# Nesting an edge stage's questions for further groups of slots

## The edit

For the further groups (k from 2 on) the question for k + 1 is placed inside the body that runs when the answer for k is yes. On POOL that is `n > k` alone. On DVE the outer question is `nn > k`, and `n > k` stands inside it ahead of `weigh`; on PE `nn > k` holds `encode` and, inside, `n > k` and `collect`. For PE's k = 2 both questions stay side by side, with the projection between them, and the nesting begins at 3. In the last tile, which has no next one, `n > k` alone is nested. What runs for a yes keeps its order. The form needs nn to be at least n in every tile; the tiles are sorted by number of edges.

```diff
--- before.py
+++ after.py
@@ -787,10 +787,14 @@
                                     gate(pool, rec_turned, 2 * t, passed)
                                     gate(pool, hd_used, t, passed)
                                 fetch_tile(t + 1, 1 - b)
-                            for k in range(2, GMAX):
+                            def further(k):
                                 with pool.If(n > k):
                                     for s in range(GS * k, GS * k + GS):
                                         gather(b, s)
+                                    if k + 1 < GMAX:
+                                        further(k + 1)
+
+                            further(2)
 
                         gate(pool, staged, 1, passed)
                         fetch_tile(0, 0)
@@ -867,14 +871,28 @@
                             after(pe, oo_ready, t)
                             for k in range(2):
                                 collect(b, k, before)
-                            for k in range(2, GMAX):
-                                if not is_last(t):
+
+                            def further(k):
+                                if is_last(t):
+                                    with pe.If(n > k):
+                                        collect(b, k, before)
+                                        if k + 1 < GMAX:
+                                            further(k + 1)
+                                else:
                                     with pe.If(nn > k):
                                         encode(1 - b, k, upto)
-                                if k == 2:
-                                    project(t)
-                                with pe.If(n > k):
-                                    collect(b, k, before)
+                                        with pe.If(n > k):
+                                            collect(b, k, before)
+                                        if k + 1 < GMAX:
+                                            further(k + 1)
+
+                            if not is_last(t):
+                                with pe.If(nn > 2):
+                                    encode(1 - b, 2, upto)
+                            project(t)
+                            with pe.If(n > 2):
+                                collect(b, 2, before)
+                            further(3)
                             if not is_at(t, 0):
                                 sums(t - 1, 1 - b, P)
 
@@ -1024,12 +1042,22 @@
                             ch.run(v.reciprocal(rl[:], rl[:]))
                             if not is_last(t):
                                 score(1 - b, 1, upto)
-                            for k in range(2, GMAX):
-                                with v.If(n > k):
-                                    weigh(b, k, before)
-                                if not is_last(t):
+
+                            def further(k):
+                                if is_last(t):
+                                    with v.If(n > k):
+                                        weigh(b, k, before)
+                                        if k + 1 < GMAX:
+                                            further(k + 1)
+                                else:
                                     with v.If(nn > k):
+                                        with v.If(n > k):
+                                            weigh(b, k, before)
                                         score(1 - b, k, upto)
+                                        if k + 1 < GMAX:
+                                            further(k + 1)
+
+                            further(2)
                             ch.end()
                             if is_last(t):
                                 finish(t, b, upto)
```

## The computation

```python
h = (x @ W.T).reshape(n, H, D)
h_src, h_dst = h[src], h[dst]
alpha = einsum('ehd,hd->eh', h_src, a_src) + einsum('ehd,hd->eh', h_dst, a_dst)
enc = relu(edge_attr @ edge_W.T + edge_b).reshape(-1, H, D)
alpha = leaky_relu(alpha + sum(enc * h_dst, axis=-1), 0.2)
attn = segment_softmax(alpha, dst)
out = segment_sum(h_src * attn[..., None], dst) + bias
```

## The kernel as it stood

| | us |
|---|---|
| median of three runs | 3300.74 (3295.55 to 3308.47) |
| the profiled execution | 3275.94 |
| its span, first to last instruction | 3274.2 |
| busy in the span: PE, PEld, DVE, ACT, POOL | 2143.4, 1611.7, 1500.5, 595.3, 1252.5 |

### One profiled run, no edit

One profiled execution on the slowest core, in us unless ns is written; L12 is line 12 of the kernel. 1 busy time (PEld: TensorE's weight loads), 2 busy tenths in 40 slices (PEclk: granted clock), 3 DMA queues, 4 the chain that ended last, 5 costly groups with the idle time before them and its releaser, 6 DMA issues. The chain is left out here.

```text
span 3274.2 us, 35308 instructions
## 1 busy us (share of the span) xinstructions
PE 2143.4 (65%) x8703; PEld 1611.7 (49%) x8704; DVE 1500.5 (46%) x3029; ACT 595.3 (18%) x1505; POOL 1252.5 (38%) x1251
## 2 busy tenths in 40 slices
PE   6792655565555655655555645465539999999996
PEld 3562333343333433433333433344427888888885
DVE  5507656655655555555555554545542122121211
ACT  3540111111111111111111100022212222222221
POOL 4100544454444544555544545315551211212121
PEclk7895676776777777777777767776659999999998
DMA  7320333333333332333333323243332322223224
GB/s 245 137 79 11 107 97 87 83 97 85 90 88 87 88 90 82 88 87 91 88 87 84 89 80 85 66 133 113 113 132 36 74 46 62 60 37 62 62 35 102
DMA packets 159743, 283.78 MB, mean 87 GB/s; under 512 B 29162, under 2 KB 118228, under 8 KB 158868
## 3 DMA queue, kind: packets, MB, share of 16 engines
q0 software_dynamic: 71312, 179.36, 22.0%
q1 hardware_dynamic: 80012, 83.93, 8.2%
q10 hardware_dynamic: 8312, 19.39, 1.7%
HBM read 214.44 MB, written 74.53 MB: 88 GB/s over the span
## 5 line engine op out<-in xcount | busy, mean ns | idle before, releaser
L769 POOL DMA_INDIRECT hbuf<-table,recb x847 | 805.1, 951 | 527.3 <-issue 511.8
L826 PE MATMUL psum<-msg,ident 128*128 128x256 f32 x1840 | 590.5, 484 | 454.0 <-DVE msg L985 453.0
L826 PEld LDWEIGHTS psum<-msg,ident 128*128 128x128 f32 x1840 | 450.9, 250 | 600.6 <-DVE msg L985 489.1
L974 DVE SCALAR_TENSOR_TENSOR prod<-psum,hd 128x1024 f32<-128x1024 f32 x230 | 281.4, 1223 | 563.4 <-DMA srci<-in_src 373.2
L1385 POOL DMA_INDIRECT acc<-yo,id_now x104 | 161.4, 1552 | 635.9 <-DVE yo L1658 608.7
L1448 PE MATMUL psum<-f_xT,fw 128*128 128x256 f32 x1664 | 379.1, 386 | 30.2 <-issue 17.6
L1458 PE MATMUL psum<-fw,hT 128*128 128x256 f32 x1664 | 367.8, 379 | 0.0
L1448 PEld LDWEIGHTS psum<-f_xT,fw 128*128 128x128 f32 x1664 | 321.4, 194 | 80.7 <-issue 20.8
L1458 PEld LDWEIGHTS psum<-fw,hT 128*128 128x128 f32 x1664 | 312.1, 190 | 40.3
L1499 ACT ACTIVATE hT<-psum,fb 128x256 f32<-128x256 f32 x416 | 194.9, 473 | 597.1 <-PE psum L1448 551.6
L817 PE MATMUL psum<-ew,recT 128*128 128x512 bf16 x460 | 172.1, 487 | 190.5 <-ACT recT L911 179.8
(11 more groups left out here) (310 smaller groups left out, 2426.8 us busy)
## 6 DMA issues: line engine op xcount, KB each, us to landing
xr<-xs SPq DMA_DIRECT2D x53, 260.0 KB, 2.7
hbuf<-table,recb POOLq DMA_INDIRECT x847
fw<-in_w ACTq DMA_DIRECT2D x12, 1024.0 KB, 7.3
table<-tab SPq DMA_DIRECT2D x49, 136.0 KB
recs<-rec ACTq DMA_DIRECT2D x3, 2216.0 KB
xnd<-xn SPq DMA_DIRECT2D x49, 128.0 KB
xrow<-xnd SPq DMA_DIRECT2D x49, 128.0 KB
q2d<-qsq SPq DMA_DIRECT2D x49, 128.0 KB
```

Source lines behind the costliest of these rows:

```text
L769: pool.indirect_dma_start(hbuf[:, b, s, :], None, table, bass.IndirectOffsetOnAxis(ap=rec_i[:, b, s, REC // 2 - 1:REC // 2], axis=0)).then ...
L826: mm = pe.matmul(AC[:, 0:C], ident[:], msg[:, k % 2, s, :], start=(k == 0 and s == 0), stop=False, skip_group_check=True)
L974: v.scalar_tensor_tensor(out=prod[:, k % 2, :, :], in0=Z[k % 2], scalar=0.0, in1=bc(hd[:, b, 0:C], 1, GS), op0=ALU.max, op1=ALU.mult).then ...
```

## Measured

New time over old: 0.9889, so faster.

The changed kernel took 3264.88 us in the median (3262.28 to 3278.6), beside 3304.6 us (3295.55 to 3312.43) of the kernel before in the same comparison: ratio 0.9889, 95% interval 0.985 to 0.9929. A second comparison of the same two kernels gave 0.9922 (0.9898 to 0.9946), 3247.9 against 3275.99 us. So it is faster by 0.8 to 1.1%, by the medians 28 and 40 us.

What follows compares the result with a forecast made beforehand. A ring of waits was taken to bound the edge stage, with no engine full. 12.8 (DVE) + 3.2 + 5.2 (PE) - 1 (jump) = 20 us, POOL 0, so 3300.74 - 20 = 3281 us; range 3243 to 3303.

Steps and rivals of the forecast that it cites:

- 8 boundaries: Starts of tiles 8, 10 to 22, where POOL's fetch waits for DVE's L1004; DVE's shorter tail gains 12.8 us.
- The hold: Edge stage: while POOL gathers in a row, what PE has done is seen late; claimed to end with the gathers.
- PE's terms: PE's removed questions: 0.4 us at each of 8 boundaries, 3.2 us, plus 5.2 us in tiles 2, 4 and 6.
- three-group tiles: Tiles 0 to 5; PE's gain of 4.2 us ahead of tile 6, 0.5 each for tiles 2 and 4.
- The jump out of the unrolled tiles: The two tiles ahead of the loop jump over code perhaps not loaded; a loss of 1 us, bounds 0 and 6.
- Code loading: Rival, chance 0.08: a "no" jumps to code not loaded and the engine stops; +20 us, 3321.
- Hidden: Rival, chance 0.24: `staged` holds POOL's fetch and takes the boundaries' gain back; some 5 us stays, 3296.
- five-group tiles: Tiles 22 to 39, five groups of gathers each; no end of questions on the ring, still 37 to 41 us.
- even boundaries: Starts of even tiles 8 to 22, bound by DVE, where each pair gains the full 1.64 us, 1.27 for the last.
- Shorter holds: Rival, chance 0.12: fewer PE instructions keep transposes of 18 five-group tiles from being held, 2 us each; 56 us, 3245.
- the ring: Edge stage: no engine is full; POOL's gathers, PE's transposes, ACT's staging and DVE's products wait for each other, tile by tile.

Runs made afterwards that it cites:

- b_stage: The changed kernel with ACT staging the next fetch ahead of its copies of the transposes; ratio 1.0246 to the kernel before.
- a_before: The kernel before, unchanged, run again as a second look at the same program; ratio 0.9994.
- b_after: The changed kernel, unchanged, run again in a second comparison with the kernel before; ratio 0.9922.
- b_pe_dve: The kernel before with only PE's and DVE's questions nested, POOL asking as before; ratio 0.9903.
- b_dve_more: The kernel before with eleven more DVE questions that never reached the trace, so it serves as its series' unchanged kernel; ratio 1.0008.
- c_dve_more: The kernel before with eleven more DVE questions a tile, all answered no and present in the trace; ratio 1.0049.
- c_sums: The changed kernel with PE's six sums moved to the tile after, behind its transposes; ratio 0.9719 to the kernel before, 3188.24 us.

## Afterwards

### Why the prediction was right

**The count and the place of DVE's questions** were right. L1002's idle time was to fall to about 1.0 us and fell to 0.99; 8 boundaries were to give 12.8 us and gave 12.5 with DVE's part alone. In the other direction it holds roughly: eleven more questions cost 1.0049, of which tiles 7 to 22 show 8.9 us where 16 were expected.

**The hold** carried the rest of the argument, and b_stage shows by experiment that POOL's gathers in a row go with it. That it ends with the gathers is not so in every case: b_stage has a release in the middle of a run. Ends of matmuls are modelled, so whether such a result is ready and only seen late can't be told from these rows.

**PE's terms.** 3.2 us for the boundaries and 5.2 for the three-group tiles were expected; PE's part alone gave 2.4 in tiles 7 to 22 and 4.1 in tiles 0 to 6, the latter within scatter. Of the 5.2 us, 4.2 were put on tile 6; no run shows at what point of a batch results begin to be held, so that term has no measured ground. What the runs showed is that the projection is still held there, 5.4 us instead of 8.6, and gets through before the gathers' end. The prediction left out that PE's and DVE's parts help each other: together they gave 23.4 to 28.1 us in tiles 7 to 22 and 6.1 to 7.8 in tiles 23 to 38 (after against a_before, b_after and b_pe_dve against b_dve_more), where the separate edits add up to 15.8 and to 0.9. This is the mis-sized step. The prediction took PE's results to "stay held until the gathers end" in the boundaries and allowed PE 0.4 us each; in 3 or 4 of the 8 odd tiles, with both engines' questions nested, that wasn't so.

**POOL** was taken at 0, and 0.9991 and the equality of b_pe_dve and b_after agree.

**The jump out of the unrolled tiles** was charged 1 us. At tile 1 it didn't occur: the idle time before the first step fell from 2.37 to 0.34 us. At the entry into the loop, tile 2, it fell from 6.25 to 5.33 (4.6 to 4.9 in the other kernels with DVE nested), less than the 2.0 us of eleven questions, so up to 1 us may have been lost there. **Code loading** is dead: between 400 and 2050 us the same 2 and 1 instruction packets were fetched.

**Hidden** is half true, in the odd and most five-group tiles, where DVE's gain turned into a longer wait for PE; it isn't true at the even boundaries, as forecast. **Shorter holds** came partly: not in all five-group tiles, but in 35 to 38 of b_after (1.1 to 3.1 us each against b_dve_more) and, in the first profile of after, in tiles 32, 35 and 37 against a_before (2.9, 1.5 and 2.8 us). In the first five-group tiles nothing was gained, as the prediction said.

**The size.** The predicted ratio, 3281 to 3300.74, was 0.994, beside 0.9889 and 0.9922. The 20 us of the sum and the measured 28 to 40 differ by about the surplus above. The first median, 3264.88, lies 4 us below the forecast's own 3269 to 3291 and inside the whole range only because that takes in the shorter holds; the second gain, 28 us, lies inside the forecast's 10 to 32. The pairs of tiles 7 to 22 became shorter by 3.4 us on average in the first profile (against a_before) and by 2.9 in b_after, not the 1.5 to 2.5 named as a sign. So the place and price of DVE's questions were foreseen, and with them 12.8 us; that the total came near is in part because the range was wide.

**What stays open:** which condition lets a batch of transposes through early; whether the hold comes from POOL's issuing or from the transfers that it starts, which no run separates; and why the last tiles (39 to 47) of one program take 438 to 450 us.

### What to carry to other kernels

Sort a tail of questions by whose wait it prolongs: the same "no", at 0.19 us on VectorE and 0.26 us on TensorE, was worth its full price where VectorE opened the next step of the ring (the even tiles), and nothing where it waited anyway. Two edits that look independent can each bring nothing alone and something together, as in the odd tiles, so test them alone and together. And before an idle gap is closed, ask what gets through in it: here GpSimd's pause was the time in which TensorE's results became visible, and moving the work ahead of the transposes brought 1.5% alone and 2% on top of the nesting, at a higher granted clock there.

### What the hardware showed that was not expected

While GpSimd gathers in a row, results of TensorE are seen late, by 10.7 and 13.6 us after their modelled end in two tiles of b_stage. One program's time differed by 0.9% between series (3276 to 3305 us), while two of its executions agreed within 0.5 us over the eight odd and the eight even four-group tiles (317.7 and 318.1, 212.2 and 212.3). And a ring of waits can change its order within one program: in c_dve_more, c_sums and the first profile of after, long and short tiles changed places for four to six tiles, and in the first two they fell back.
